# A graph layer's first chunk: adjacency matmuls ahead of the head matmuls, engine lists laid anew

## The edit

In chunk 0 the rows of two blocks are issued ahead of their heads, and in the first four blocks of chunk 1 each block's rows ahead of its heads. VectorE's list of chunk 0 is written out in a new order (`first_chunk`, `second_chunk`; `compare_block` holds the comparisons of one block as before, `turn_next` the transposes, `evacuate_tile` and `turn_x2_sums` are the two parts of `evacuate`); ScalarE's split of comparisons and the places of its first parts change with it. x2 is loaded a tile at a time, as the adjacency's tiles in the same buffer are transposed. The opening warms with 22 matmuls instead of 34, the wait for operands with 12 instead of 48, without waiting for second parts first, and the 96 matmuls in chunk 0 (`keep_warm_in_chunk`) go.

```diff
 PARTS = 3
 GROUP = 8
 ACT_STEPS = 9
-ACT_FIRST = (12, 10, 11, 11, 11, 11, 9, 10)
+ACT_FIRST = (10, 11, 13, 11, 13, 7, 10, 7)
 X2_FROM = 4
-WARM_OPENING = 34
-WARM_OPERANDS = 48
-WARM_STOP = 96
-WARM_COLS = 112
+WARM_OPENING = 22
+WARM_OPERANDS = 12
...
-            sp.wait_ge(turned, K)
-            for b in (0, 2, 1, 3):
-                sp.dma_start(x2raw[b * Q:(b + 1) * Q, :, :].rearrange("p (c k) f -> p c (k f)", k=K),
-                             x2_v[b]).then_inc(x2_landed, 16)
+            sp.wait_ge(adj_landed[K - 1], 16 * NB)
+            for t in range(K):
+                sp.wait_ge(turned, t + 1)
+                for b in (0, 2, 1, 3):
+                    sp.dma_start(x2raw[b * Q:(b + 1) * Q, t * NT // K:(t + 1) * NT // K, :].rearrange(
+                        "p (c k) f -> p c (k f)", k=K),
+                        x2_v[b, :, t * NC // K:(t + 1) * NC // K]).then_inc(x2_landed, 16)
...
-            def load_chunk(n):
-                for t in range(K):
+            def load_chunk(n, tiles=range(K)):
+                for t in tiles:
...
-            pool.wait_ge(x2_landed, 16 * NB)
-            load_chunk(1)
+            pool.wait_ge(x2_landed, 16 * NB * K)
+            load_chunk(1, range(K // 2))
             pool.wait_ge(x2_top, 1)
             pool.partition_all_reduce(x2top[:, 1:2], x2top[:, 0:1], P, RMAX).then_inc(x2_topall, 1)
+            load_chunk(1, range(K // 2, K))
...
-            project(range(2))
+            project(range(3))
             pe.wait_ge(x_landed[1], 16 * NB)
             turn_x(range(NC // 2, NC))
-            project(range(2, NC))
+            project(range(3, NC))
...
-            pe.wait_ge(second_ready, 2)
...
+            def add_heads(par, c, t, k, first, stop):
+                for h in range(H):
+                    bank, at = (2 * t, h * HB) if h < 3 else (2 * t + 1, 0)
+                    mm = pe.matmul(ps[:, bank, at:at + HB], ringf8[:, c % RING, h, t * P:(t + 1) * P, k],
+                                   head_parts[:, c * K + k, h],
+                                   start=h in first, stop=stop, skip_group_check=True)
                 return mm
+            def add_row(par, c, t, k, r, width, start, stop):
+                return pe.matmul(ps[:, 2 * t + 1, HB:HB + width],
+                                 maskTf8[:, par, c, t * P:(t + 1) * P, k],
+                                 z_x2_part[:, c * K + k, r, 0:width],
+                                 start=start, stop=stop, skip_group_check=True)
+            def add_x2(c):
+                for t in range(K):
+                    for k in range(K):
+                        for q in range(2):
+                            pe.matmul(ps[:, 2 * t + 1, HB + H * G:HB + H * G + F],
+                                      maskTf8[:, 0, c, t * P:(t + 1) * P, k], x2part[:, q, c * K + k, :],
+                                      start=False, stop=False, skip_group_check=True)
+            def add_rows(par, c, t, width=H * G + F, kept=0):
+                for k in range(K):
+                    for r in range(2):
+                        if kept == 0 or k < K - 1 or r == 0:
+                            add_row(par, c, t, k, r, width, c == 0 and k == 0 and r == 0, False)
+            def heads_behind_rows(n, par, c):
+                wait_apart(pe, [(b_ready, n * NC + c + 1)])
+                for t in range(K):
+                    for k in range(K):
+                        mm = add_heads(par, c, t, k, (0,) if c == 0 and k == 0 else (),
+                                       c == NC - 1 and k == K - 1)
+                    if t == K - 1:
+                        mm.then_inc(b_used, 1)
+                    elif c == NC - 1:
+                        mm.then_inc(acc_done, 1)
+            def first_rows(c):
+                pe.wait_ge(second_ready, c // 2 * 2 + 2)
+                for t in range(K):
+                    add_rows(0, c, t, H * G if c < X2_FROM else H * G + F, c == NC - 1 and t == K - 1)
+            def attend_first():
+                pe.wait_ge(turned, K)
+                first_rows(0)
+                first_rows(1)
+                heads_behind_rows(0, 0, 0)
+                heads_behind_rows(0, 0, 1)
+                first_rows(2)
+                first_rows(3)
+                heads_behind_rows(0, 0, 2)
+                pe.wait_ge(x2_second, 1)
+                for c in range(X2_FROM):
+                    add_x2(c)
+                heads_behind_rows(0, 0, 3)
+                first_rows(4)
+                first_rows(5)
+                heads_behind_rows(0, 0, 4)
+                heads_behind_rows(0, 0, 5)
+                first_rows(6)
+                first_rows(7)
+                heads_behind_rows(0, 0, 6)
+                heads_behind_rows(0, 0, 7)
+                add_row(0, NC - 1, K - 1, K - 1, 1, H * G + F, False, True).then_inc(acc_done, 1)
...
-                    if first and c == 2:
-                        keep_warm_in_chunk(WARM_STOP, par)
-                    if first and c % 2 == 0:
-                        pe.wait_ge(second_ready, c + 2)
-                    if first and c == X2_FROM:
-                        pe.wait_ge(x2_second, 1)
...
+                    if n == 1 and c < NC // 2:
+                        if c == 0:
+                            pe.wait_ge(turned, (n + 1) * K)
                         for t in range(K):
+                            if c == 0:
+                                wait_apart(pe, [(act_evac, n * K + (t + 1 - K)),
+                                                (dve_evac, n * K + (t + 1 - K))])
+                            add_rows(par, c, t)
+                        heads_behind_rows(n, par, c)
+                        continue
...
                 for k, h in steps[0:2]:
                     greater(0, 0, 0, k, h)
-                for j in range(2):
-                    first_parts(j)
+                first_parts(0)
                 for k, h in steps[2:act_count(0, 0)]:
                     last = greater(0, 0, 0, k, h)
                 last.then_inc(act_steps, 1)
+                first_parts(1)
                 for c in range(1, NC):
                     if c == 2:
-                        for j in (2, 3, 4):
-                            first_parts(j)
-                    if c == 4:
+                        first_parts(2)
+                        first_parts(3)
+                    if c == 3:
                         act.wait_ge(x2_scale, 1)
                         act.activation(x2part[:, 0], x2raw, ACT.Copy, scale=x2top[:, 2:3]).then_inc(x2_first, 1)
+                        first_parts(4)
+                    if c == 4:
                         first_parts(5)
                     if c == 6:
-                        for j in (6, 7):
-                            first_parts(j)
+                        first_parts(6)
+                        first_parts(7)
...
-                    if c == 0 and second:
-                        row_exponentials()
                     if c == 0 and not second:
                         elu_exponential(n - 2)
-                    if c == (2 if second else 3):
+                    if c == (1 if second else 3):
                         evacuate(n - 1)
+                    if c == 1 and second:
+                        row_exponentials()
...
+            def first_chunk():
+                product(0)
+                dve.wait_ge(*s_there(0, 0))
+                compare_block(0, 0, 0)
+                second_parts(0)
+                product(1)
+                product(2)
+                product(3)
+                compare_block(0, 0, 1)
+                dve.wait_ge(s_turned, 1)
+                dve.tensor_copy(s_rows[:], ps[:, 6, 0:P]).then_inc(s_row_ready, 1)
+                turn(0, 0, 2)
+                compare_block(0, 0, 2)
+                turn(0, 0, 3)
+                second_parts(1)
+                dve.wait_ge(turned, K)
+                mask_group(0, 0, 0)
+                mask_group(0, 0, 1)
+                x2_maximum()
+                second_parts(2)
+                product(4)
+                second_parts(3)
+                x2_scales()
+                product(5)
+                mask_group(0, 0, 2)
+                x2_rest()
+                row_exponents()
+                compare_block(0, 0, 3)
+                product(6)
+                mask_group(0, 0, 3)
+                compare_block(0, 0, 4)
+                second_parts(4)
+                second_parts(5)
+                product(7)
+                compare_block(0, 0, 5)
+                mask_group(0, 0, 4)
+                compare_block(0, 0, 6)
+                mask_group(0, 0, 5)
+                second_parts(6)
+                second_parts(7)
+                compare_block(0, 0, 7)
+                dve.wait_ge(part_ready, 8)
+                turn(1, 1, 0)
+                mask_group(0, 0, 6)
+            def second_chunk():
+                dve.wait_ge(*s_there(1, 1))
+                compare_block(1, 1, 0)
+                mask_group(0, 0, 7)
```

(99 more changed lines are left out.)

## The computation

```
x   = layernorm(x + elu(gat(x, adj, W, a)))          # 4096 nodes, 128 features, 4 heads
x   = layernorm(x + gin(x, x2, adj, ...))            # (2+eps) * adj @ x and adj @ x2, 3 layers each, merged
gat: hp = x @ W;  e[h,i,j] = leaky_relu(s[h,i] + d[h,j], 0.2), only where adj[i,j] > 0
     out = softmax_j(e) @ hp
```

## Baseline

| | before |
|---|---|
| time, median (range) | 715.9 us (715.6 to 716.1) |
| profiled execution, its span | 716.11 us, 714.3 us |
| TensorE busy | 691.4 us (97%) |
| VectorE, ScalarE, GpSimd busy | 532.9, 523.8, 220.7 us |
| head matmuls: mean, idle time just before them | 222 ns, 2.5 us in all |
| chain that ended last | PE 77%, ACT 20%, issue 2%, DVE 1% |

### Its profile

The page is one execution under the profiler, slowest core; times in us unless marked ns, Lnnn a source line. Parts: engine busy times, 40 slices in busy tenths (PEclk is TensorE's granted clock), DMA queues, the critical chain, the costliest instruction groups (busy, mean ns, idle before and its releaser), DMA issues.

```text
span 714.3 us, 17684 instructions
## 1 busy us (share of the span) xinstructions
PE 691.4 (97%) x7387; PEld 573.4 (80%) x7387; DVE 532.9 (75%) x889; ACT 523.8 (73%) x744; POOL 220.7 (31%) x237
## 2 busy tenths in 40 slices
PE   9599999999999999999999999999999999999995
PEld 9499998998999999999999999999984444444443
DVE  2999989999998999899899899989877011111104
ACT  2799999999989989999998999999632232222232
POOL 4106524467446419408434141440511000000000
PEclk9889999999999999999999999999999999999998
DMA  8969999419609706903940010000016022444001
GB/s 178 99 135 222 106 184 162 50 60 187 67 2 231 78 4 195 109 11 119 149 45 24 39 17 1 2 10 23 2 50 217 16 67 110 147 148 141 6 16 30
DMA packets 47466, 61.73 MB, mean 86 GB/s; under 512 B 22944, under 2 KB 40992, under 8 KB 44960
## 3 DMA queue, kind: packets, MB, share of 16 engines
q0 software_dynamic: 18432, 16.79, 25.1%
q1 hardware_dynamic: 28768, 43.73, 19.6%
q10 hardware_dynamic: 192, 0.13, 0.1%
HBM read 94.11 MB, written 16.84 MB: 155 GB/s over the span
## 4 chain that ended last, share of the span: by engine, by line
PE 77%; ACT 20%; issue 2%; DVE 1%; POOL 0%; DVEq 0%; ACTq 0%; POOLq 0%
PE ps L658 26%; PE ps L668 24%; ACT ring L807 17%; PE ps L703 16%; PE ps L685 5%; PE ps L693 2%; PE ps L588 1%; ACT parts L814 1%; PE ps L580 1%; ACT parts L841 0%; PE ps L558 0%; PE ps L609 0%; PE ps L739 0%; PE ps L745 0%; ACT s_all L803 0%
## 5 line engine op out<-in xcount | busy, mean ns | idle before, releaser
L807 ACT ACTIVATE ring<-s_all,dbig 128x512 fp8e4<-128x512 f32 x589 | 431.4, 855 | 24.2 <-PE ps L658 24.2
L658 PE MATMUL ps<-parts,ring 128*128 128x132 f16 x4096 | 410.9, 222 | 2.5 <-ACT sums L865 2.5
L668 PE MATMUL ps<-parts,maskT 128*128 128x260 f16 (+1 forms) x2048 | 385.1, 269 | 0.0
L658 PEld LDWEIGHTS ps<-parts,ring 128*128 128x128 fp8e4 x4096 | 321.0, 97 | 28.3 <-issue 3.0
L1199 DVE TENSOR_SCALAR ring<-s_all,dneg 128x512 uint8<-128x512 f32 x435 | 229.9, 622 | 13.1 <-PE ps L658 13.0
L668 PEld LDWEIGHTS ps<-parts,maskT 128*128 128x128 fp8e4 x2048 | 161.0, 97 | 0.0
L1181 DVE TENSOR_TENSOR ring<-ring,maskT 128x2048 int32<-128x2048 int32 x64 | 147.5, 2306 | 3.2 <-ACT ring L807 3.0
L496 POOL DMA_DIRECT2D mask<-in_adj_dram x128 | 80.0, 640 | 64.3 <-DMA mask<-in_L_gnn_x_dram 26.3
L1310 DVE TENSOR_TENSOR sums<-ps,xs 128x512 f32<-128x512 f32 x7 | 4.8, 691 | 119.5 <-PE ps L693 119.5
L703 PE MATMUL ps<-maskT,mask 128*128 128x512 fp8e4 x384 | 90.0, 387 | 0.0
L703 PEld LDWEIGHTS ps<-maskT,mask 128*128 128x128 f16 x384 | 36.8, 96 | 52.9 <-issue 8.0
(11 more groups left out here) (137 smaller groups left out, 407.7 us busy)
## 6 DMA issues: line engine op xcount, KB each, us to landing
mask<-in_adj_dram POOLq DMA_DIRECT2D x128, 128.0 KB, 14.1
mask_words<-maskT SPq DMA_DIRECT2D x6, 2048.0 KB, 7.4
maskT<-mask_words SPq DMA_DIRECT2D x4, 2048.0 KB, 8.5
s_all<-s_rows SPq DMA_DIRECT2D x7, 1024.0 KB, 9.6
ring<-mask_words SPq DMA_DIRECT2D x2, 2048.0 KB, 11.1
xs<-in_x_dram SPq DMA_DIRECT2D x8, 256.0 KB, 6.9
mask<-in_L_gnn_x_dram SPq DMA_DIRECT2D x4, 512.0 KB, 7.6
x_sums<-x_turned_sums SPq DMA_DIRECT2D x128, 16.0 KB, 3.1
```

Source lines behind the costliest of these rows:

```text
L658: mm = pe.matmul(ps[:, bank, at:at + HB], ringf8[:, c % RING, h, cols, k], head_parts[:, c * K + k, h], start=(c == 0 and k == 0 and (h == ...
L668: mm = pe.matmul(ps[:, 2 * t + 1, HB:HB + width], maskTf8[:, par, c, cols, k], z_x2_part[:, c * K + k, r, 0:width], start=False, stop=done ...
L807: return act.activation(ringf8[:, c % RING, h, :, k], s_all[:, par, h, :], ACT.Relu, bias=dbig[:, c * K + k, h:h + 1], scale=STEP_GAIN, sa ...
```

## A guess before measuring

TensorE, hardly stopping from about 49.5 us, was taken as the bound. Removing 4.9 us and starting 5.4 earlier, less 2 of waits, was summed to about 8.5 us saved: 707.4 us, range 703.5 to 711.5.

## Measured

Change in run time: +0.45%.

The changed kernel takes 718.63 us (median of six runs, 718.44 to 719.6), the kernel before, on the same chip, 715.75 us: a ratio of 1.0045, 95% interval 1.0033 to 1.0056. It is slower by 2.9 us where 8.5 us less were forecast.

What follows compares the result with a forecast made beforehand.

Steps and rivals of the forecast that it cites:

- Opening and start of chunk 0: Ahead of chunk 0: opening starts about 1.8 us earlier; adjacency matmuls start near 44 us instead of 49.5.
- the 22 warming matmuls of the opening: In the opening: 22 warming matmuls instead of 34 would end near 8.6 us instead of about 12.3.
- the 12 before chunk 0: Before chunk 0: 12 warming matmuls, 24 records at 0.2 us, fit ahead of the end of VectorE's work.
- The lead ahead of chunk 1: Through chunk 0: 4.9 us removed plus 5.4 from the earlier start, less 2 of waits, about 8.5 us saved.
- 4.9 us removed: Inside chunk 0: dropping the 96 small matmuls saves 4.88 us.
- 5.4 us from the earlier start: Start of chunk 0: adjacency matmuls near 44 instead of 49.5 us; the opening's 1.8 us is included.
- 2 us of new waits in chunk 0: Inside chunk 0: blocks run up against VectorE's list, adding 2 to 3 us, partly made good at the seam.
- The step that failed: From chunk 1's end to the kernel's end: savings or additions made earlier reach the end nearly whole.
- The way to the other side: Chunk 0: TensorE at its lower level for some 30 us adds about 15, ending near 722; slower given 0.04.

## Looking back

### Why the prediction was wrong

The main cause, outright: the change made TensorE about 10 us earlier at the start of chunk 1, but VectorE and ScalarE, which feed it and copy out its sums, had hardly any time free. They came to the copying out of chunk 1's sums at 175.5 us, ScalarE 0.3 us earlier than in the kernel before and VectorE 1.8 us later. TensorE had ended chunk 1 at 169.2 us, waited 7.0 us for that copying (at the seam from chunk 1 to chunk 2), and then worked for 5.9 us mostly at the lower clock (granted 0.52), which lost 2.6 us. With TensorE kept busy in that wait the kernel took 716.5 instead of 718.6 us; with the sums copied out a block earlier at that one seam it took 714.6.

Point by point:

- *Opening and start of chunk 0: right.* An earlier opening by 1.8 us and adjacency matmuls near 44 us were forecast; x's first matmuls came 2.2 us earlier, and the adjacency matmuls began at 45.0 us where attention had begun at 49.5. Two details were off: the 22 warming matmuls of the opening ended at 9.8 us, not 8.6, and the 12 before chunk 0 didn't fit ahead of VectorE's work but ended about 0.8 us after it (its last second part ended at 44.2).
- *The lead ahead of chunk 1: right in size, not in each term.* With 4.9 us removed, 5.4 us from the earlier start and 2 us of new waits in chunk 0, a lead of about 8.5 us was forecast (these terms give 8.3). The removed matmuls gave 4.9 us, the earlier start 4.6, and only about 1 us was lost in chunk 0; the 1.7 us that TensorE had waited before chunk 1 went too. That makes about 10 us at the start of chunk 1. The larger wait, 3.2 us for a mask, came in chunk 1, where none was forecast; at the end of chunk 1 the lead was 6.5 us.
- *The step that failed:* "what the change saves or adds ahead of the end of chunk 1 therefore reaches the end nearly whole." It was drawn from the stretch from 200 to 490 us, where TensorE is indeed busy all the time, and was applied to the stretch ahead of it. The sum had no term for a wait behind chunk 1, and there 7.0 us came, and 2.6 us were lost at the lower clock after them. In the stretch up to the end of chunk 1 of the kernel before, TensorE's busy time had hidden the limit: the warming matmuls, and work that came just in time, filled its gaps. The chain of waits of the kernel before, from 220 us back to 20, says what bound it (share of that stretch by line; L807 are ScalarE's comparisons):

```profile
by line: ACT ring L807 60.6%; PE ps L658 11.4%; PE ps L668 10.3%; issue 5.0%; ACT parts L814 3.9%; ACT parts L841 1.8%; PE ps L609 1.7%; PE ps L580 1.7%; ACT s_all L803 0.9%; ACT sums L865 0.9%; DVE sums L1071 0.6%; ACT sums L859 0.2%; DVE 
```

  From 28 to 176 us ScalarE was busy 147.92 of 148 us and VectorE 142.71, TensorE 137.48 and its weight loads 131.78. ScalarE's 20% of the chain in the profile before lay almost wholly in this stretch, and it was passed over. The new order left these two engines their work: 405 operations and 290.6 us together in that stretch before, 401 and 288.1 us after. The Trainium skill's page "Perfetto Trace Analysis" (section "Identifying the Most-Contended Engine") says that matmul busy time is no good measure of how close TensorE is to its limit, and that for ScalarE and VectorE occupancy is a fair one. This case agrees: ScalarE, busy 147.92 of 148 us, is the engine on which most of the chain lay.
- *The way to the other side: the mechanism was named, at the wrong place.* TensorE at its lower clock in chunk 0, after fewer warming matmuls, was to cost 15 us. The adjacency matmuls of the first two blocks took 3.99 us where those of the next two took 3.85, so the smaller warming cost next to nothing there; the lower clock came 130 us later, behind the wait that the earlier finish itself made.

ScalarE alone doesn't hold that seam: with the reciprocals of chunk 0's sums moved ahead, ScalarE came 3.1 us before VectorE to the copying out, TensorE waited for VectorE, and the time stayed at 719.1 us. How much of the forecast 8.5 us an order of VectorE's list could give back is open: with the copying out a block earlier at that one seam 4.3 us came back, against the same kernel with its loop written out, and TensorE then waited 2.1 us for a mask of chunk 2.

### What to carry to other kernels

An engine that shows 97% busy can still be fed just in time: before a lead is carried to the end, follow the chain of waits back through the very stretch in which it is made, and look for an engine there that has no gap. If one engine's work is brought forward, ask what it will find at the next fixed place in the others' lists, here the copying out of its sums, and move that place too. A lead that turns into one long wait can cost more than it brought: here TensorE worked mostly at its lower clock for 5.9 us behind the wait, and 120 small matmuls put into it took 2.1 us off.

### What the runs showed of the hardware

After 7.0 us without work TensorE was at the lower level for the greater part of the next 5.9 us (granted 0.52). With the copying out a block earlier at that seam it fell to that level as it came back from a wait of only 2.1 us (granted 0.53 from 189 to 192 us). The length of a wait alone did not decide it: after 3.2 us of waiting for a mask in chunk 1 the changed kernel kept its full clock (granted 1.00 from 139 to 150 us), and after 3.3 us at the same place the same kernel with its loop written out had 0.69.

VectorE's comparisons are not always 0.41 us. VectorE and GpSimd in chunk 1, after:

```profile
129.54 7.33 DVE L1216 TENSOR_SCALAR ring<-s_all,dneg 128x512 uint8<-128x512 f32 x7
140.35 2.87 DVE L1216 TENSOR_SCALAR ring<-s_all,dneg 128x512 uint8<-128x512 f32 x7
...
153.42 4.09 DVE L1216 TENSOR_SCALAR ring<-s_all,dneg 128x512 uint8<-128x512 f32 x7
...
131.12 1.23 POOL L317 TENSOR_TENSOR sums<-sums 128x528 f32<-128x528 f32 x1 [0.18 <-POOL sums L312]
```

Seven comparisons take 7.33 us while GpSimd adds up chunk 0's sums, and 2.87 us eleven microseconds later, when it does not. Before the change the like seven took 7.77 us; there TensorE was late enough not to notice, now it waited 3.2 us for their mask. The seven at 153.42 us, those of the last block, take 4.09 us; GpSimd had gone on at 152.54. In the run with the reciprocals moved ahead GpSimd went on at 142.35 instead, and the slow comparisons moved with it, from the last block (now 2.87 us) to block 5 (4.08 instead of 2.87):

```profile
143.23 4.08 DVE L1216 TENSOR_SCALAR ring<-s_all,dneg 128x512 uint8<-128x512 f32 x7
...
157.12 2.87 DVE L1216 TENSOR_SCALAR ring<-s_all,dneg 128x512 uint8<-128x512 f32 x7
```

So part of VectorE's fullness ahead of the seam came from GpSimd, an estimated 5.7 us in these two blocks (7.33 + 4.09 less twice 2.87); what the seam would gain without it wasn't tried. The Trainium skill's page "SBUF — State Buffer" (section "SBUF: two separate sides") says that VectorE, in some of its modes, and GpSimd take a shared pair of ports in turn, each holding it for a whole instruction. The traces agree as far as they go, with 1.05 us a comparison against 0.41 and the move just told; which mode the comparisons ran in, no run here shows.
